# Two graph attention layers: values scaled and rounded in one ScalarE pass, low part from the product on VectorE

## What was changed

Before, ScalarE multiplies each tile of `wh` by `v_col` in place, two passes for a pair, and then rounds the pair into `v_hi` in a third pass; VectorE subtracts `v_hi` from the scaled `wh` for the whole pair at once. After, ScalarE writes the scaled values straight into `v_hi`, two passes for a pair, and `wh` keeps its unscaled values. VectorE computes `wh * v_col - v_hi` in two scalar_tensor_tensor passes, one for each tile. The semaphore `v_made`, between the scaling and the rounding pass, is gone.

```diff
 def values_rest(n, m):
-    pair = slice(2 * m, 2 * m + 2)
     dve.wait_ge(v_hi_made, NQ * n + m + 1)
-    nc.vector.tensor_tensor(v_lo[:, pair, 0:FV], wh[:, pair, 0:FV], v_hi[:, pair, 0:FV].bitcast(F32),
-                            ALU.subtract).then_inc(v_lo_made, 1)
+    for kt in (2 * m, 2 * m + 1):
+        ins = nc.vector.scalar_tensor_tensor(
+            out=v_lo[:, kt, 0:FV], in0=wh[:, kt, 0:FV], scalar=v_col[:, kt:kt + 1],
+            in1=v_hi[:, kt, 0:FV].bitcast(F32), op0=ALU.mult, op1=ALU.subtract)
+    ins.then_inc(v_lo_made, 1)
...
 def values_high(n, m):
...
     for kt in (2 * m, 2 * m + 1):
-        ins = nc.scalar.activation(wh[:, kt, 0:FV], wh[:, kt, 0:FV], ACT.Copy,
+        ins = nc.scalar.activation(v_hi[:, kt, 0:FV], wh[:, kt, 0:FV], ACT.Copy,
                                    scale=v_col[:, kt:kt + 1])
-    ins.then_inc(v_made, 1)
-    act.wait_ge(v_made, NQ * n + m + 1)
-    nc.scalar.activation(v_hi[:, 2 * m:2 * m + 2, 0:FV], wh[:, 2 * m:2 * m + 2, 0:FV],
-                         ACT.Copy).then_inc(v_hi_made, 1)
+    ins.then_inc(v_hi_made, 1)
```

More of the change, by code:

```diff
@@ L184, in gat_kernel @@
         beta_in_3 = sem("beta_in_3")
-        v_made = sem("v_made")
         v_hi_made = sem("v_hi_made")
```

## What the kernel has to compute

```python
h = jnp.maximum(_layernorm(x, axis=-1), 0.0)
Wh = jnp.einsum('bnf,fo->bno', h, W)
f1, f2 = Wh @ a[:Fout], Wh @ a[Fout:]
e = leaky_relu(f1[:, :, None] + f2[:, None, :], negative_slope=0.2)
attention = softmax(where(adj == 0, NEG_INF, e), axis=-1)
x = x + attention @ Wh          # layer 0
x = x + elu(attention @ Wh)     # layer 1, with its own W and a
```

## The kernel as it stood

| | before |
|---|---|
| median of 3 runs | 1899.74 us (1899.18 to 1901.28) |
| profiled execution, its own time | 1899.53 us |
| its span | 1897.7 us |
| granted TensorE clock, mean | 0.994 |
| TensorE (PE) busy | 1834.0 us, 97% |
| VectorE (DVE) busy | 1612.3 us, 85% |
| ScalarE (ACT) busy | 1248.7 us, 66% |
| GpSimd (POOL) busy | 735.7 us, 39% |
| chain that ended last | PE 73%, DVE 15%, issue 4%, POOL 4%, ACT 3% |

### Profiler output for the unedited kernel

One profiled execution on the slowest core, in us unless ns is written; L12 is line 12 of the kernel. 1 busy time (PEld: TensorE's weight loads), 2 busy tenths in 40 slices (PEclk: granted clock), 3 DMA queues, 4 the chain that ended last, 5 costly groups with the idle time before them and its releaser, 6 DMA issues.

```text
span 1897.7 us, 38784 instructions
## 1 busy us (share of the span) xinstructions
PE 1834.0 (97%) x14192; PEld 1772.2 (93%) x14192; DVE 1612.3 (85%) x2615; ACT 1248.7 (66%) x2993; POOL 735.7 (39%) x1115
## 2 busy tenths in 40 slices
PE   4899999999999999999999999999999999999997
PEld 3899999999999999999999999999999999999997
DVE  5969789797897978889698897988979888798996
ACT  4758667576666767657576675766758666676743
POOL 1634517245261633606345063541616326163000
PEclk9899999999999999999999999999999999999999
DMA  5652656565564663846637465474655737447442
GB/s 148 72 70 54 71 90 86 72 123 79 93 99 58 131 84 82 109 71 123 78 83 102 87 112 68 94 100 109 90 56 107 95 101 98 58 63 95 76 70 67
DMA packets 72189, 167.25 MB, mean 88 GB/s; under 512 B 5440, under 2 KB 51264, under 8 KB 63808
## 3 DMA queue, kind: packets, MB, share of 16 engines
q0 software_dynamic: 18432, 100.67, 45.2%
q1 hardware_dynamic: 53568, 64.11, 10.8%
HBM read 315.62 MB, written 16.91 MB: 175 GB/s over the span
## 4 chain that ended last, share of the span: by engine, by line
PE 73%; DVE 15%; issue 4%; POOL 4%; ACT 3%; DMA 1%; SPq 0%; DVEq 0%; POOLq 0%; ACTq 0%
PE acc L787 14%; PE acc L789 14%; PE acc L788 14%; PE ps_w L750 10%; DVE g_lo L426 6%; DVE g_full L411 6%; PE acc_odd L789 5%; PE acc_odd L787 5%; PE acc_odd L788 5%; PE ps_h L738 2%; POOL scaled L359 2%; PE acc L784 1%; PE acc L750 1%; ACT g_hi L649 1%; POOL rstd L356 1%
## 5 line engine op out<-in xcount | busy, mean ns | idle before, releaser
L787 PE MATMUL acc<-v_hi,g_hi 128*128 128x258 f32 x3072 | 889.2, 289 | 12.0 <-DVE g_lo L426 10.9
L789 PE MATMUL acc<-v_hi,g_lo 128*128 128x258 f32 x3072 | 870.0, 283 | 0.0
L788 PE MATMUL acc<-v_lo,g_hi 128*128 128x258 f32 x3072 | 867.9, 283 | 0.0
L426 DVE TENSOR_TENSOR g_lo<-g_full,g_hi 128x1024 fp32r<-128x1024 f32 x512 | 625.2, 1221 | 156.2 <-ACT g_hi L649 100.3
L411 DVE SCALAR_TENSOR_TENSOR g_full<-beta_b,r_col,adj_t 128x512 f32<-128x512 f32 x1024 | 741.6, 747 | 16.4 <-DMA beta_b<-beta_rows 2.4
L649 ACT ACTIVATE g_hi<-g_full 128x1024 fp32r<-128x1024 f32 x512 | 541.0, 1057 | 179.1 <-DVE g_full L411 175.5
L787 PEld LDWEIGHTS acc<-v_hi,g_hi 128*128 128x128 f32 x3072 | 581.3, 189 | 23.3 <-DVE g_lo L426 21.9
L788 PEld LDWEIGHTS acc<-v_lo,g_hi 128*128 128x128 f32 x3072 | 582.3, 190 | 0.9
L789 PEld LDWEIGHTS acc<-v_hi,g_lo 128*128 128x128 f32 x3072 | 581.0, 189 | 0.0
L372 POOL DMA_DIRECT2D xres<-expy x64 | 56.9, 889 | 697.8 <-DVE expy L494 375.5
L611 ACT ACTIVATE wh<-ps_w 128x258 f32<-128x258 f32 x240 | 92.6, 386 | 331.3 <-PE ps_w L750 331.3
(11 more groups left out here) (72 smaller groups left out, 1756.1 us busy)
## 6 DMA issues: line engine op xcount, KB each, us to landing
adj_t<-in_adj POOLq DMA_DIRECT2D x64, 1024.0 KB, 13.8
xres<-expy POOLq DMA_DIRECT2D x64, 512.0 KB, 5.3
xres<-in_x SPq DMA_DIRECT2D x32, 512.0 KB, 5.5
out_x<-xres SPq DMA_DIRECT2D x32, 512.0 KB, 3.4
beta_b<-beta_rows SPq DMA_DIRECT2D x16, 768.0 KB, 5.5
x_in<-in_x SPq DMA_DIRECT2D x96, 128.0 KB, 3.4
beta_b<-beta_rows SPq DMA_DIRECT2D x16, 256.0 KB, 4.2
wcat<-in_L_gnn_W SPq DMA_DIRECT2D x2, 256.0 KB, 6.9
```

The costliest lines, as they stand in the source:

```text
L426: nc.vector.tensor_tensor(g_lo[:, s % GS, :, :], g_full[:, s % GF, :, :], g_hi[:, s % GS, :, :].bitcast(F32), ALU.subtract).then_inc(g_lo_ ...
L787: nc.tensor.matmul(bank(c, t)[:, 0:FW], hi, v_hi[:, kt, :], start=False, stop=False)
L788: nc.tensor.matmul(bank(c, t)[:, 0:FW], hi, v_lo[:, kt, :], start=False, stop=False)
L789: ins = nc.tensor.matmul(bank(c, t)[:, 0:FW], lo, v_hi[:, kt, :], start=False, stop=(kt == T - 1))
```

## Expected

The prediction took VectorE to bound the steps where values are made: 6.5 pairs at 247 ns gave 1.6 us a phase, 26 us over 16 phases, less a fifth 21 us. It forecast 1921 us, range 1908 to 1934 us.

## On the chip

The kernel now needs 1.0% more time.

The changed kernel takes 1918.96 us (median of 4 runs, 1918.38 to 1919.11) against 1900.08 us before in the same comparison (4 runs), a ratio of 1.0100 with a 95% interval of 1.0086 to 1.0114. It is slower by 18.9 us. The profiled execution has a span of 1917.3 us against 1897.7 us, 19.6 us more, at the same granted clock of 0.994.

The account below looks back on a forecast made before the run.

Parts of the forecast that it names:

- VectorE bounds this stretch: Where value tiles are made, around phase changes: VectorE is busy 8.00 us of 8, so time added there moves the next matmuls.
- Nothing for the saved ScalarE pass: Where values are made: removing a 635 ns ScalarE pass per pair, 81.3 us in all, was counted as no gain.
- The rival way: Where values are made: ScalarE's order is the hidden limit, 1.3 us a phase net back, near 1880 us; chance of faster 0.08.
- The price of a pair: VectorE's low parts of values: two passes replacing one subtraction cost 206 to 288 ns more a pair, taken as 247 ns.
- How many pairs count: At each phase change: 6.5 of eight pairs delay the matmuls, 1.6 us a phase, 26 us over 16 phases.
- the discount: At transitions between phases: some have slack, so a fifth comes off the 26 us, leaving 21 us.

## Looking back

### Why the prediction was right

**Main cause.** The time rose from 1900.1 to 1919.0 us because the low parts of the values cost VectorE 24 us more (110.5 us against 86.5 us), and VectorE sets the pace in just the steps in which they are made. Two things make up the 24 us. A second instruction a pair costs 0.07 us: with the old subtraction merely split in two, the kernel took 1906.4 us, against 1899.9 us of the kernel before. A factor read from an SBUF column costs another 57 ns of busy time an instruction: with VectorE's two passes alone, ScalarE as before, the kernel took 1905.9 us with a constant 1.0 as factor and 1919.3 us with 1.0 read from a column. So the split brings some 6 us and the column some 13 us.

**VectorE bounds this stretch: right.** The prediction said that VectorE time added where the values are made moves the matmuls. One more VectorE pass of 0.27 us in each of the eight steps in which a pair is made took the kernel from 1900.2 to 1920.9 us, and the same passes in steps 8 to 15 of a phase left it at 1899.5 us. VectorE's share of 85% over the whole span wouldn't have told the two apart; its 8.00 us of 8 in the windows of that stretch did.

**Nothing for the saved ScalarE pass: right.** With ScalarE's new sequence and VectorE's old single pass the kernel took 1900.7 us against 1899.9 us before, a ratio whose interval, 0.9994 to 1.0013, holds 1, though ScalarE had 74 us less to do. The rival way, in which ScalarE was the hidden limit and the time would fall to 1880 us, is ruled out by that, although the chain of waits before did pass two scaling passes of the values and, behind them, the rounding of the edge weights (984.75 to 987.18 us). The size of that rival doesn't follow from its own numbers: 0.64 us for each of 6.5 pairs, less 1.6 us, would be 2.6 us a phase and not 1.3.

**The price of a pair: too high.** The prediction took 247 ns as the price of a pair, the middle of 206 to 288, from the records of a scalar_tensor_tensor over 256 columns (482 ns in the mean, 441 ns by busy time over count) against the old pass of 676 ns. The traces give 188 ns (24.0 us over 128 pairs). Both bounds were too high, the upper one most: it took the mean of one record for the price of a pass, while neighbouring passes overlap in the record. The lower one was near: 441 ns against the 432 ns of busy time of a new pass (110.5 us over 256). The row used also reads its factor from a column, so it had the column's price in it without the prediction saying so; passes with a constant as factor took 95.8 us, which is 73 ns a pair and less than half of the right price.

**How many pairs count: nearly right, and the discount wrong.** The prediction counted 6.5 pairs a phase in 16 phases and took off a fifth for passages with slack. The intervals between the reductions that come once a phase grew by 1.13 and 1.53 us in turn: six pairs after a layer 0 phase and eight after a layer 1 phase. The prediction had read its count from a passage of the first kind, where the last pairs don't count, and used it for both kinds. TensorE's lack of idle time at 980 to 988 us was taken for slack; it was a lead of buffered tiles that was used up just at the end of the stretch, at 989.56 us, where a matmul starts 0.05 us after VectorE has made the low part of the edge weights that it needs. Slack stood almost only in the opening phase, which lost some 0.2 us. Sixteen phases have 15 passages between them, eight of the first kind and seven of the second: 104 pairs at 188 ns are 19.6 us, the growth of the span (the median grew by 18.9 us). The forecast of 21 us came so close by luck: a price a third too high met a discount that wasn't due.

On the split, the Trainium skill, in "VectorE: DVE Perf Modes", section "The TRN2 errata", states that every VectorE instruction with its source in SBUF pays a fixed cost and gives 58 cycles beside one cycle a column at 0.96 GHz, which makes a split cost 60 ns as an estimate. The trace agrees roughly: the split here cost 73 ns a pair by busy time (9.4 us over 128).

### What to carry to other kernels

Before work is moved from one engine to another, find which engine is full in the steps where that work is done, from windows of a few microseconds and not from the share over the span: here 75 us taken from ScalarE were worth nothing and 24 us given to VectorE cost 19 us, while an extra VectorE pass in each of eight steps outside that stretch was free. An engine that follows with buffered work shows no idle time until its lead is used up, so look at the end of the stretch for slack. And price an instruction from a row with the same kind of operands, by busy time over count: on VectorE the multiplication was free here, the second instruction and the factor's column weren't.

### What the runs showed of the hardware

Over 257 columns a scalar_tensor_tensor took 420 ns with a constant factor and 474 ns with the factor read from an SBUF column, and a plain tensor_tensor 421 ns. The value of the factor played no part, since a column of ones gave 474 ns too.

A second effect I hadn't looked for: GpSimd's busy time fell from 735.7 to 599.8 us with the change. Nothing of its own work is changed. Two kernels with ScalarE as before and two scalar_tensor_tensor passes a pair on VectorE differ in the factor's place alone; first the one with the constant 1.0, then the one with a column of ones (groups of instructions of GpSimd):

```profile
L359 POOL TENSOR_TENSOR scaled<-moment,rstd 128x1 f32<-128x1 f32 (+1 forms) x244 | 168.4, 690 | 19.1
...
L353 POOL TENSOR_TENSOR vareps<-moment,eps 128x1 f32<-128x1 f32 (+1 forms) x244 | 130.2, 533 | 367.9 <-DVE moment L446 361.9 <-issue 0.2
```

```profile
L353 POOL TENSOR_TENSOR vareps<-moment,eps 128x1 f32<-128x1 f32 (+1 forms) x244 | 96.8, 397 | 493.3 <-DVE moment L446 487.4 <-issue 0.2
...
L359 POOL TENSOR_TENSOR scaled<-moment,rstd 128x1 f32<-128x1 f32 (+1 forms) x244 | 87.6, 359 | 19.1
```

The timeline shows what decides the length of a small GpSimd pass. Once VectorE is in the middle of a pass with two SBUF inputs, the GpSimd pass lasts until 0.05 us after the end of that pass. First two steps before the change, under a `g_full`, which is a scalar_tensor_tensor with its factor from a column, and under a `g_lo`; then one after it (start us, us, engine, instruction):

```profile
983.17 0.75 DVE L411 SCALAR_TENSOR_TENSOR g_full<-beta_b,r_col,adj_t 128x512 f32<-128x512 f32 x1
983.27 0.71 POOL L353 TENSOR_TENSOR vareps<-moment,eps 128x1 f32<-128x1 f32 x1
...
984.67 1.43 POOL L359 TENSOR_TENSOR scaled<-moment,rstd 128x1 f32<-128x1 f32 x1
984.83 1.22 DVE L426 TENSOR_TENSOR g_lo<-g_full,g_hi 128x1024 fp32r<-128x1024 f32 x1
```

```profile
992.38 0.84 DVE L468 SCALAR_TENSOR_TENSOR v_lo<-wh,v_col,v_hi 128x257 fp32r<-128x257 f32 x2
...
992.53 0.34 POOL L352 TENSOR_TENSOR vareps<-moment,eps 128x1 f32<-128x1 f32 x1 [1.98 <-DVE moment L445]
...
993.14 0.74 DVE L410 SCALAR_TENSOR_TENSOR g_full<-beta_b,r_col,adj_t 128x512 f32<-128x512 f32 x1
...
993.70 0.23 POOL L358 TENSOR_TENSOR scaled<-moment,rstd 128x1 f32<-128x1 f32 x1
```

The pass of 1.43 us, which starts under a `g_full` still in work, ends at 986.10 us and `g_lo` at 986.05 us; the pass of 0.23 us ends at 993.93 us and `g_full` at 993.88 us. The second is short because it starts late under its VectorE pass, not because it is let through. Counted over the traces, 473 of the 732 passes `vareps`, `scaled` and `shift` before and 409 after end 0.03 to 0.07 us after such a VectorE pass, of either operation; most of the others, which start outside one or within some 0.1 us of its start, take 0.19 us. What differs is which passes they meet: 149 ended with a `g_lo` before, with 196 us in all, and 85 after, with 99 us (144 with the constant, 90 with the column of ones). So the change shifts where in the step GpSimd's passes start; what in the new timing does it wasn't separated.

The Trainium skill, in "SBUF — State Buffer", section "Who interferes with whom", states that a VectorE instruction with two SBUF inputs contends with a GpSimd instruction that reads SBUF. The trace agrees for tensor_tensor (1.43 us, to the end of `g_lo`) and for scalar_tensor_tensor with a factor from a column (0.71 us, to the end of `g_full`). No run shows a gain or loss of time from GpSimd's shorter passes: 104 pairs at their price account for the growth of the span, and the changed kernel, with less GpSimd time, was the slower one.
